# Loading, summing and rounding the last stage's weights in three earlier stages

### What does this kernel compute?

```python
def bit_linear(x, w, b):
    gamma_x = jnp.clip(jnp.max(jnp.abs(x), axis=-1, keepdims=True), 1e-05, None)
    scale_x = 127.0 / gamma_x
    x_dq = jnp.clip(jnp.round(x * scale_x), -128.0, 127.0) / scale_x
    x_ste = x + jax.lax.stop_gradient(x_dq - x)
    gamma_w = jnp.clip(jnp.mean(jnp.abs(w)), 1e-05, None)
    w_dq = jnp.clip(jnp.round(w / gamma_w), -1.0, 1.0) * gamma_w
    w_ste = w + jax.lax.stop_gradient(w_dq - w)
    return jnp.einsum('bsd,hd->bsh', x_ste, w_ste) + b
gate = jax.nn.silu(bit_linear(x, gate_w, gate_b))
val = bit_linear(x, val_w, val_b)
return bit_linear(gate * val, out_w, out_b)
```

### Which lines change?

The three loads are issued at the end of the first stage's list of loads. ScalarE sums the absolute values inside retention, two before it copies `usb` and the third before it copies `yt`. TensorE spreads the sums at the start of channel attention, VectorE forms the means and reciprocals while it waits for GpSimd's `rstd`, and GpSimd clips and rounds all three matrices in nine operations over 128 x 2048 values, after the normalised queries are ready. From the swiglu stage and from causal attention all of this work is gone. The tiles move to the allocation that lasts for the whole kernel.

```diff
@@ wkv_phase, sync and gpsimd
             for n in range(RAW // 2):
                 load_experts(sp, a, g, n)
+            for n, w in enumerate(BIT_NAMES):
+                sp.dma_start(g.bit_raw[n][:], a[w]).then_inc(g.bit_loaded[n], 16)
...
+            nc.gpsimd.memset(g.ones[:], 1.0).then_inc(ones_ready, 1)
...
@@ retention_phase, scalar
             split(range(2, RING - LATE_LOWS))
+            for n in range(2):
+                sum_sizes(nc, act, g, n)
             act.wait_ge(u_made, 1)
             nc.scalar.copy(usb[:, 0], ps_u[0][:]).then_inc(u0_taken, 1)
             act.wait_ge(ut_made, 1)
             nc.scalar.copy(*turned(0)).then_inc(ut0_ready, 1)
             split(range(RING - LATE_LOWS, RING))
+            sum_sizes(nc, act, g, 2)
+            act.wait_ge(g.sums_ready, len(BIT_NAMES))
...
@@ gated_phase, sync and scalar
-            else:
-                for n, w in enumerate(BIT_NAMES):
-                    sp.dma_start(g.bit_raw[n][:], a[w]).then_inc(g.bit_loaded[n], 16)
...
-            if not routed:
-
-                for n in range(len(BIT_NAMES) - 1):
-                    sum_sizes(nc, act, g, n)
-                act.wait_ge(g.sums_ready, len(BIT_NAMES) - 1)
...
@@ channel_attention_phase, gpsimd, vector and tensor
             norm.on_gpsimd(nc, pool, g)
 
+            pool.wait_ge(q_ready, NT)
+            pool.wait_ge(gw_steps, 2)
+            for n in range(len(BIT_NAMES)):
+                w = g.bit_raw[n][:]
+                nc.gpsimd.tensor_scalar(w, w, g.gw_inv[:, n:n + 1], -1.0, ALU.mult, ALU.max).then_inc(clipped, 1)
+                pool.wait_ge(clipped, 2 * n + 1)
+                nc.gpsimd.tensor_scalar(w, w, 1.0, MAGIC_ROUND, ALU.min, ALU.add).then_inc(clipped, 1)
+                pool.wait_ge(clipped, 2 * n + 2)
+                nc.gpsimd.tensor_scalar(g.bit_wq[n][:], w, MAGIC_ROUND, None, ALU.subtract).then_inc(rounded, 1)
+            pool.wait_ge(rounded, len(BIT_NAMES))
...
-            norm.on_vector(nc, dve)
+            scales = Steps(dve, gw_steps)
+
+            def mean_sizes():
+
+                dve.wait_ge(spread_made, 1)
+                scales(nc.vector.tensor_scalar(g.gw[:], ps_m[2][:, 0, 0:len(BIT_NAMES)], 1.0 / (HID * C), 1e-5,
+                                               ALU.mult, ALU.max))
+                scales.on(nc.vector.reciprocal(g.gw_inv[:], g.gw[:]))
+
+            norm.on_vector(nc, dve, beside=[mean_sizes])
...
+            nc.tensor.matmul(ps_m[2][:, 0, 0:len(BIT_NAMES)], g.ones[:], g.bit_sums[:], start=True,
+                             stop=True).then_inc(spread_made, 1)
             keep_busy(nc, g, ps_m[1][:, 0], 28)
             all_queries(0)
             keep_busy(nc, g, ps_m[0][:, 0], 8)
+            pe.wait_ge(gw_steps, 1)
...
@@ causal_attention_phase, vector
-            def mean_sizes():
-
-                scales = Steps(dve, gw_steps)
-                dve.wait_ge(spread_made, 1)
-                scales(nc.vector.tensor_scalar(g.gw[:], ps_sums, 1.0 / (HID * C), 1e-5, ALU.mult, ALU.max))
-                scales(nc.vector.reciprocal(g.gw_inv[:], g.gw[:]))
-
-            def clip_weights(k):
-
-
-                n, i = divmod(k, 2)
-                w = g.bit_raw[n][:]
-                if i == 0:
-                    nc.vector.tensor_scalar(w, w, g.gw_inv[:, n:n + 1], -1.0, ALU.mult, ALU.max).then_inc(clipped, 1)
-                else:
-                    dve.wait_ge(clipped, k)
-                    nc.vector.tensor_scalar(w, w, 1.0, MAGIC_ROUND, ALU.min, ALU.add).then_inc(clipped, 1)
...
-                if n == 1:
-                    mean_sizes()
-                if within(n - 2, 2 * len(BIT_NAMES)):
-                    clip_weights(n - 2)
...
@@ causal_attention_phase, scalar
-            sum_sizes(nc, act, g, len(BIT_NAMES) - 1)
             act.wait_ge(qt_made, 1)
             nc.scalar.copy(qt[:].rearrange("p h b t -> p h (b t)"), ps_q[:]).then_inc(qt_ready, 1)
...
-            def round_weights(n):
-                act.wait_ge(clipped, 2 * (n + 1))
-                nc.scalar.activation(g.bit_wq[n][:], g.bit_raw[n][:], ACT.Identity, bias=minus_magic[:]).then_inc(
-                    rounded, 1)
...
-                if n in (4, 6):
-                    round_weights((n - 4) // 2)
             transposed(NGC - 1)
-            round_weights(2)
-            act.wait_ge(rounded, len(BIT_NAMES))
...
@@ causal_attention_phase, tensor
-                if n == 1:
-                    pe.wait_ge(set_ready, 1)
-                    pe.wait_ge(g.sums_ready, len(BIT_NAMES))
-                    nc.tensor.matmul(ps_sums, ones[:], g.bit_sums[:], start=True, stop=True).then_inc(spread_made, 1)
```

More of the change, by code:

```diff
@@ L414, in _ @@
             pool.wait_ge(kst_ready, NT)
+            pool.wait_ge(ones_ready, 2)
         @block.vector
@@ L1369, in channel_attention_phase @@
     stats_done = ph.sem("stats_done")
+    spread_made = ph.sem("spread_made")
+    gw_steps = ph.sem("gw_steps")
+    clipped = ph.sem("clipped")
+    rounded = ph.sem("rounded")
     def entry(u, m):
@@ L1635, in causal_attention_phase @@
     tri = ph.sb("tri", [P, T], BF16)
-    ones = ph.sb("ones", [P, P])
-    minus_magic = ph.sb("minus_magic", [P, 1])
+    zero = ph.sb("zero", [P, 1])
     exp_loaded = ph.sb("exp_loaded", [P, 1])
@@ L1653, in causal_attention_phase @@
     ps_o = [ph.ps("o", [P, BANK])[:, 0:C], ps_q[:, 0]]
-    ps_sums = ps_q[:, 1, 0:len(BIT_NAMES)]
     first_loaded = ph.sem("first_loaded")
@@ L1658, in causal_attention_phase @@
     table_loaded = ph.sem("table_loaded")
-    spread_made = ph.sem("spread_made")
-    gw_steps = ph.sem("gw_steps")
     tri_ready = ph.sem("tri_ready")
@@ L1677, in causal_attention_phase @@
     stats_done = ph.sem("stats_done")
-    clipped = ph.sem("clipped")
-    rounded = ph.sem("rounded")
     FIRST = (("causal_hmask", hmask), ("causal_tri", tri_in), ("causal_blocks", blocks))
@@ L1703, in _ @@
             norm.on_gpsimd(nc, pool, g)
-            nc.gpsimd.memset(ones[:], 1.0).then_inc(set_ready, 1)
-            nc.gpsimd.memset(minus_magic[:], -MAGIC_ROUND).then_inc(set_ready, 1)
+            nc.gpsimd.memset(zero[:], 0.0).then_inc(set_ready, 1)
             pool.wait_ge(first_loaded, 16 * len(FIRST))
@@ L1775, in _ @@
         def _(act):
-            act.wait_ge(set_ready, 2)
-            nc.scalar.activation(exp_loaded[:], minus_magic[:], ACT.Exp).then_inc(table_loaded, 1)
-            sum_sizes(nc, act, g, len(BIT_NAMES) - 1)
+            act.wait_ge(set_ready, 1)
+            nc.scalar.activation(exp_loaded[:], zero[:], ACT.Exp).then_inc(table_loaded, 1)
             act.wait_ge(qt_made, 1)
@@ L2188, in program @@
         g.va_loaded = whole.sem("va_loaded")
+        g.ones = whole.sb("ones", [P, P])
+        g.bit_raw = [whole.sb(f"bit_raw{n}", [P, CH * HID]) for n in range(3)]
+        g.bit_wq = [whole.sb(f"bit_wq{n}", [P, CH * HID], BF16) for n in range(3)]
+        g.gw_inv = whole.sb("gw_inv", [P, 3])
+        g.gw = whole.sb("gw", [P, 3])
+        g.bit_sums = whole.sb("bit_sums", [P, len(BIT_NAMES)])
+        g.sums_ready = whole.sem("sums_ready")
+        g.bit_loaded = [whole.sem(f"bit_loaded{n}") for n in range(3)]
         g.ca_sel = whole.sb("ca_sel", [P, 2, NGRP, P], F32R)
@@ L2223, in program @@
             with ExitStack() as last:
[L2224 to L2231, removed]
                 with ExitStack() as inner:
```

### What did one profiled run look like?

The page is one execution under the profiler, slowest core; times in us unless marked ns, Lnnn a source line. Parts: engine busy times, 40 slices in busy tenths (PEclk is TensorE's granted clock), DMA queues, the critical chain, the costliest instruction groups (busy, mean ns, idle before and its releaser), DMA issues. The chain is left out here.

```text
span 289.7 us, 6199 instructions; the slowest of 8 cores (287.4 to 289.7 us)
## 1 busy us (share of the span) xinstructions
PE 238.3 (82%) x2448; PEld 201.5 (70%) x2448; DVE 182.7 (63%) x411; ACT 133.1 (46%) x270; POOL 107.1 (37%) x103
## 2 busy tenths in 40 slices
PE   0169874979999989999998898876898789988874
PEld 0114363976989879999988765554788778978552
DVE  1569997553445377445454868833786449877793
ACT  1347340052323276455425256661657575872711
POOL 1376526059430069787700000000630491004540
PEclk9997996899999999999999999999999999999995
DMA  6999994038430007540004500000750430000001
GB/s 158 255 316 317 341 317 159 2 87 224 161 111 3 0 0 214 182 147 4 2 0 147 202 0 5 2 0 2 238 199 0 104 153 3 1 2 0 2 0 36
DMA packets 12619, 29.69 MB, mean 102 GB/s; under 512 B 1262, under 2 KB 6510, under 8 KB 11758
## 3 DMA queue, kind: packets, MB, share of 16 engines
q1 hardware_dynamic: 12352, 27.91, 30.6%
q0 software_dynamic: 240, 1.40, 1.9%
HBM read 29.05 MB, written 0.26 MB: 101 GB/s over the span
## 5 line engine op out<-in xcount | busy, mean ns | idle before, releaser
L1183 POOL TENSOR_TENSOR experts_low<-ahead_moe_raw,experts_high 128x768 fp32r<-128x768 f32 x18 | 35.2, 1964 | 24.9 <-ACT experts_high L1146 24.8
L1414 DVE TENSOR_REDUCE ca_neg_max<-ca_ps_m 128x2 fp32r<-128x512 f32 x32 | 20.5, 686 | 5.5 <-PE ca_ps_m L1517 5.5
L1483 ACT ACTIVATE ca_prob<-ca_ps_s 128x512 f32<-128x512 f32 x32 | 16.5, 602 | 9.0 <-PE ca_ps_s L1538 8.3
L1221 DVE TENSOR_TENSOR moe_hid_l<-moe_hid,moe_hid_h 128x512 fp32r<-128x512 f32 x13 | 14.3, 1097 | 8.9 <-ACT moe_hid_h L1169 8.9
L163 PE MATMUL wkv_ps_free<-all_ones_bf 128*128 128x128 bf16 x100 | 7.8, 249 | 13.2 <-DVE wkv_shift L429 13.2
L121 POOL TENSOR_TENSOR swi_in_rstd<-swi_in_var,all_minus_half 128x2 f32<-128x2 f32 x1 | 0.7, 698 | 48.0 <-DVE swi_in_var L111 48.0
L1195 DVE TENSOR_TENSOR moe_silu<-moe_silu,moe_ps_u 128x512 f32<-128x512 f32 x13 | 8.9, 687 | 14.0 <-ACT moe_silu L1152 14.0
L1256 PE MATMUL moe_ps_g<-experts_xh,experts_high 128*128 128x256 f32 x52 | 15.1, 290 | 1.8 <-POOL experts_low L1183 1.1
L163 PEld LDWEIGHTS wkv_ps_free<-all_ones_bf 128*128 128x128 bf16 x100 | 7.2, 113 | 13.2 <-issue 13.1
L1146 ACT CAST experts_high<-ahead_moe_raw 128x768 fp32r<-128x768 f32 x18 | 14.9, 829 | 1.1 <-PE moe_ps_y L1279 1.1
L1798 ACT ACTIVATE causal_prob<-causal_ps_s,causal_neg 128x128 f32<-128x128 f32 x32 | 11.4, 377 | 8.5 <-DVE causal_neg L1741 8.5
(11 more groups left out here) (364 smaller groups left out, 753.3 us busy)
## 6 DMA issues: line engine op xcount, KB each, us to landing
ahead_moe_raw<-in_moe_w SPq DMA_DIRECT2D x13, 768.0 KB, 5.6
swi_w_swi_raw<-in_swi_w SPq DMA_DIRECT2D x1, 2304.0 KB, 10.0
wkv_xs<-in_x_all SPq DMA_DIRECT2D x4, 512.0 KB, 8.5
all_v<-in_ctx SPq DMA_DIRECT2D x2, 1024.0 KB, 16.1
all_vt<-in_ctx_t SPq DMA_DIRECT2D x1, 2048.0 KB, 21.2
wkv_kin<-in_ca_k SPq DMA_DIRECT2D x1, 1024.0 KB, 13.2
ahead_ret_pack<-in_ret_pack SPq DMA_DIRECT2D x1, 1024.0 KB, 15.4
last_bit_raw<-in_bit_gate_w SPq DMA_DIRECT2D x1, 1024.0 KB, 6.4
```

The costliest lines, as they stand in the source:

```text
L1183: nc.gpsimd.tensor_tensor(g.low[:, t % ring], g.moe_raw[:, t % RAW], g.high[:, t % ring], ALU.subtract).then_inc(low_ready, 1)
L1221: nc.vector.tensor_tensor(hid_l[:, p % 2], hid[:, p % 2], hid_h[:, p % 2], ALU.subtract).then_inc(hid_l_ready, 1)
L1414: nc.vector.tensor_reduce(neg_max[:, u % 2, :, m, MAXROW:MAXROW + 1], ps_m[(NBLK * u + m) % 3][:], AX.X, ALU.max, negate=True).then_inc(ma ...
L1483: nc.scalar.activation(prob[:, u % 3, m], ps_s[e % 3][:], ACT.Exp).then_inc(s_taken, 1)
```

### What were the times without the change?

| What | Value |
|---|---|
| time, median of 3 runs | 291.91 us (291.16 to 292.11) |
| the profiled execution: time, span | 291.84 us, 289.7 us |
| spans of the 8 cores | 287.4 to 289.7 us |
| granted TensorE clock of the cores | 0.966 to 0.988 |
| busy share of the span: PE, DVE, ACT, POOL | 82%, 63%, 46%, 37% |
| channel attention, from its first instruction to the next stage's first | 153.5 to 202.2 us |
| swiglu stage | 202.2 to 225.1 us |
| causal attention | 225.1 to 263.7 us |

### What was expected?

The prediction took causal attention's loop to be bound by TensorE and the added work to be hidden: 291.9 - 1.4 (two waits) - 0.3 (first copy) + 0.1 (means) = 290.3 us, with a range of 288.7 to 292.3 us.

### What happened to the run time?

Change in run time: +4.9%.

The changed kernel takes 306.23 us, against 292.05 us for the kernel before in the same measurement. The ratio is 1.0492, with a 95% interval of 1.0464 to 1.052, so it is 4.9% slower, or 14.2 us.

What follows compares the result with a forecast made beforehand.

Steps and rivals of the forecast that it cites:

- the size of the added term: Channel attention: GpSimd's nine passes over 2048 values take 44.1 us and just fit in about 45 us idle behind the queries.
- one-input passes should be quicker: Channel attention: GpSimd's one-input passes should beat its two-input rate of 2448 ns for 1024 values.
- the danger: Channel attention: GpSimd's tensor_scalar runs at 1092 ns for 256 values; nine passes take 78.6 us, about 325 us; 1 in 10.
- The suspicion about VectorE: VectorE, working in SBUF beside the kernel before's only GpSimd tensor_scalar row (1092 ns), may have held that operation up.
- two waits of TensorE: Causal attention: TensorE's waits for the exponentials, 0.67 and 0.71 us, follow removed clip and rounding work; 1.4 us gained.
- 0.3 us at its start: Causal attention: the third sum delays the first copy a little; removing it gains 0.3 us, an estimate.
- some 20 us of VectorE and ScalarE work: Last stages: of more than 20 us of VectorE and ScalarE work removed, only 1.4 us stood on the path.
- The two early sums: Retention: two ScalarE sums need 4.1 us of its 4.53 us idle time, so they should be hidden.
- The passes do not slow channel attention's loop beside them: Channel attention: VectorE's loop reads PSUM and should not collide with GpSimd's passes.
- The means were charged with 0.1 us: Start of channel attention: the means fall into VectorE's wait there; 0.1 us charged.

### Why was the prediction wrong?

**The main cause.** The prediction was 290.3 us with an upper bound of 292.3 us, and 306.2 us was measured. GpSimd's nine passes over 128 x 2048 values take 59.4 us in a row, and VectorE, ScalarE and TensorE leave them only about 44 us inside channel attention. All engines meet at the stage's end, so VectorE and TensorE stood still for 15.4 us. With the passes alone taken out, channel attention fell from 63.7 to 48.9 us and the kernel from 306.2 to 289.97 us.

**The step that failed** is the size of the added term. The prediction bounded one pass by GpSimd's rate for an operation on two tensors, 2448 ns for 1024 values, so 4.9 us for 2048, and went on that "one-input passes should be quicker". Nine of them were to take 44.1 us at most and just fit; VectorE's work left 44.4 us. Measured, a pass with two operations took 7.1 to 7.2 us and one with a single operation 5.4 us. The add of two tensors over 2048 values took 4.53 us, so the bound was right for itself and wrong for the passes: each of the three forms of pass that this kernel uses is slower on GpSimd than the add of two tensors. The Trainium skill, "GPSIMD Engine Reference", section "Performance versus the Vector engine", has 4497 ns for the add of two tensors over 2048 float32 values, and the 4.53 us agree. Its section "Engine selection" calls one-input operations on GpSimd "roughly line-rate". Here that held for a copy and for the pair of minimum and maximum, 1.89 us each, and not for the three passes of this kernel; the measurement decides.

**The warning in the profile.** The only GpSimd tensor_scalar of the kernel before took 1092 ns for 256 values. The prediction saw the danger, worked out 78.6 us for nine passes and a stage 33 us longer (its 325 us adds them to the kernel before; to its own 290.3 us they make 324 us), and gave it 1 chance in 10, because VectorE worked in SBUF beside that one operation. The mechanism was the true one and the size too large: the row's 4.3 ns for a value stand against a measured 3.5 ns with two operations and 2.6 ns with one. The suspicion about VectorE explains little of it: in the changed kernel the same multiply by a pointer started 0.04 us ahead of VectorE's work and took 0.94 us, 0.15 us less. More came from the small size: such a multiply took 5.45 us over 2048 values, which with the 0.94 us for 256 makes, by estimate, 2.5 ns for a value and 0.3 us for each pass. The other way went that the row has one operation and six of the nine passes have two. Both ends of the estimate came from rows, 2.4 and 4.3 ns for a value, and the true lengths lay between. The room ended at 44 us, which is 2.4 ns for a value: nearly the whole interval between the two rows lay on the slow side, and 1 chance in 10 was far too little for it.

**What the prediction had right.** Causal attention was to gain 1.4 us from two waits of TensorE and 0.3 us at its start; it is 2.0 us shorter (36.6 instead of 38.6 us), and both waits are gone. The split is a little off: the first scores come 0.2 us sooner in the stage and the rest is 1.8 us shorter, and a third wait for the exponentials, 1.10 us before and 1.22 us now, which the prediction did not count, stays. That some 20 us of VectorE and ScalarE work were worth so little is as forecast: TensorE sets the pace of that loop. The two early sums fit into ScalarE's idle time in retention, with 0.73 us to spare. The passes do not slow channel attention's loop beside them: with 40 us of passes and with none channel attention took 48.9 us.

**Small terms.** The means were charged with 0.1 us, and channel attention without any passes is 0.2 us longer than before (48.9 against 48.7 us). The product that spreads the sums took 0.34 us ahead of TensorE's dummy products; in the changed kernel the first queries start 3.66 us after VectorE's first operation of the stage, and 3.47 us in the kernel before. The swiglu stage is 0.65 us longer on the slowest core, which the prediction did not have: TensorE idled for 15.5 us, its granted clock was at the lower level (0.50, 1.2 GHz) for the stage's first 5.6 us and at the higher one (1.00, 2.4 GHz) behind that, 0.88 over the stage, and its first 36 dummy products took 4.00 us instead of 2.17 us. Six of the eight cores show this; on the other two the clock over the stage was 0.94 and the stage as long as before. With 244 more dummy products to fill the wait the clock was 1.00 and the stage 22.9 us again, but causal attention took about 0.5 us more, and the whole kernel, 305.7 us, was not clearly quicker. The last stage is longer by some 0.2 us, as VectorE's first scaling there takes 1.04 instead of 0.81 us beside a GpSimd multiply that now starts first. So the wait for GpSimd cost about 15 us itself and 0.65 us in the stage after it.

### What carries over to other kernels?

Work moved to an idle engine is free only up to the room that the others leave before all meet; here 40 us of it cost nothing, and 59 us cost what stood over. Before moving it, find a row of the very form of operation at nearly the size in question, and do not bound it by another form on that engine, nor by its time for a value at a much smaller size. Where two rows of the profile put the added work on both sides of the room, that is an open question and deserves even chances, or a smaller dose: two of the three matrices would have fitted.

### What did the runs show of the hardware?

- GpSimd over 128 x 2048 values, each length steady within 0.1 us where it was taken more than once: copy from float32 to bfloat16 1.89 us (one record); minimum and maximum with two constants 1.89 us, with float32 and with bfloat16 output; add of two tensors 4.53 us (one record); one operation with a scalar 5.36 to 5.45 us; any other pair tried (multiply and maximum, minimum and add, add and subtract) 7.1 to 7.2 us. A single minimum is almost three times as long as minimum and maximum together.
- A pass of GpSimd did not depend on VectorE's loop in channel attention beside it, whose maximum reads PSUM: 7.09 us with it and 7.09 us while VectorE was idle.
- In the last stage, where VectorE scales 128x256 values in SBUF beside a GpSimd multiply of 128x256 values, the two do affect each other, on all eight cores of each kernel: VectorE's two scalings take 0.81 us when they start 0.04 us ahead of the multiply and 1.04 us when they start 0.04 us behind it. The multiply takes 1.09 us in the first case and 0.94 us in the second; there it is also not GpSimd's first tensor_scalar.
- In 15.5 us without work TensorE's granted clock fell from 1.00 to 0.50. It was still 0.50 for the first 5.6 us of work behind that, and then 1.00 again; over the stage that makes 0.88 on the slowest core and 0.94 on two others, and 1.00 when TensorE had been kept at work.
